# Two attention and expert layers on one core: where in a step the attention weights meet the values

## The chip, the cores and the metric

The kernel runs on one core of one Trainium2 chip. The metric is the device time of one execution in microseconds; the median of three runs before the change is 853.45 us (847.71 to 855.01). A lower time is better.

## The reference

There are 32 batches of 128 tokens with 128 features, and as many rows of a context. Two layers follow one another, each of them

```python
x = x + xattn(layernorm(x), ctx, ctx)     # 16 heads of 8 features; softmax over 128 context rows
x = x + moe(layernorm(x))                 # 8 experts, the 2 best by softmax of a gate; gated product, then down
```

The attention part computes, for each batch and head, `probs = softmax(q @ k.T * scale)` and `out = probs @ v`, joins the heads and multiplies by an output matrix. All arithmetic of the reference is in float32.

## The kernel before, in words

Each layer has an attention stage (`attention`, from line 170) and an experts stage. The change touches the attention stage alone; both layers run the same code.

The stage is a software pipeline over `STEPS`, n = 0 to 39. In step n, batch n gets its scores, batch n−3 its exponentials, batch n−4 its weighted values, batch n−5 its normalised outputs, batch n−6 its projection, and later batches their choice of experts. Every engine has the same loop written out by hand (`on_tensor`, `on_scalar`, `on_vector`, `on_gpsimd`, `on_sync`); an engine runs its instructions strictly in the order of its text and waits on semaphores (`wait_ge`) that other engines raise. Four batches are a chunk: the next chunk's keys (step n with n % 4 = 0), token transposes (1), queries (2) and values (3) are computed between them.

The 16 heads are four groups of four (`GROUPS`, `QUADS`). One group of a batch fills one bank of PSUM with 128 x 512 numbers. There are two banks for scores (`bank_s`) and two for transposed scores (`bank_st`), so the groups are taken in two pairs, and a step has two halves, each with one pair:

- `scores` (L646): scores of a group, two matmuls a half. VectorE takes each row's maximum from them (`maximum`, L1018, tile MX).
- The maxima of batch n−1 are transposed (`transpose_maxima`, L673), copied to MT by ScalarE (L926) and stored by a DMA of the SP queue (`store_shift`) as one row of the tile QD; SP waits for MT there with everything that is queued behind it.
- `transposed_scores` (L660) for batch n−3 computes scores minus maxima, with keys on the partitions. ScalarE takes `exponentials` of a group (L861) into E[:, g].
- `weigh` (L667) multiplies the exponentials of one group with the values VA into `bank_o`, in 8 records of the profile for a group. ScalarE copies the finished sums of a batch to OS (L941), TensorE transposes them (`transpose_sums`, L680), and VectorE divides by the sum of the weights (RD and ON, L1256 to L1271).
- ON is transposed (`transpose_outputs`, L676), copied to ONT (L930) and projected (`project`, L706). L688 are gate logits, L696 to L699 the ranks for the choice of experts, L608 the transposes of the context (first layer only), L616 the keys, L624 the token transposes, L629 the queries, L635 the values.

E is a single tile with four groups. `exponentials(m, g)` therefore waits until `weigh(m - 1, g)` has been done:

```python
act.wait_ge(st_done, 4 * m + g + 1)
need(act, pv_done, 4 * m - 3 + g if m else 0)
```

TensorE's halves begin with the waits `max_done, 4 * n` and `exp_done, 4 * min(n - 3, B)` (first half) and `max_done, 4 * n + 2` and `exp_done, 4 * (n - 3) + 2` (second half). Before the change, TensorE weighs groups 2 and 3 of batch n−4 in the first half of step n, and groups 0 and 1 of batch n−3 at the end of its second half. On the PE side there are no due times or costs; the order of the text is the schedule.

After the steps, POOL scatters the tokens to their experts' regions (L541), and the experts stage starts.

Of the kernel before, what the change touches and what calls it, by code (L numbers as in the profile page):

```python
# [19 lines left out]
GROUPS = HEADS // QUADS  # L20
SLOT = 32
ONES = 3 * HD
CHUNK = 4
# [12 lines left out]
def need(engine, semaphore, count):  # L36

    if not isinstance(count, int) or count > 0:
        engine.wait_ge(semaphore, count)


def build_program(nc, t):
# [9 lines left out]
    with ExitStack() as ctx:  # L52
# [112 lines left out]
        def sem(name):  # L165
            if name not in shared:
                shared[name] = ctx.enter_context(nc.semaphore(name))
            return shared[name]

        def attention(layer, place, gate, gate_b, w_low, w_high, bias, dw, KD, split, shifts, exp_out, tables_ready, pads_in, scattered, gate_in, gu_in,  # L170
# [83 lines left out]
            qh_ready, v_ready = sem("qh_ready"), sem("v_ready")  # L254
            kl_ready, ql_ready = sem("kl_ready"), sem("ql_ready")
            s_done, max_done, mt_done, mt_ready = sem("s_done"), sem("max_done"), sem("mt_done"), sem("mt_ready")
            st_done, exp_done, pv_done, os_ready = sem("st_done"), sem("exp_done"), sem("pv_done"), sem("os_ready")
            ot_done, rd_ready, on_ready = sem("ot_done"), sem("rd_ready"), sem("on_ready")
            ont_done, ont_ready, out_done, x_done = sem("ont_done"), sem("ont_ready"), sem("out_done"), sem("x_done")
            bvt_done, bvt_ready, b_done, bias_ready = sem("bvt_done"), sem("bvt_ready"), sem("b_done"), sem("bias_ready")  # L260
# [47 lines left out]
            def x_count(n):  # L308
                return sum(uses_x_bank(k) for k in range(n + 1))
# [19 lines left out]
            def is_batch(n):  # L329
                return 0 <= n < B  # L330

            def by_head(a):
                return a.rearrange("p (i k) -> p i k", i=QUADS)
# [269 lines left out]
            def on_tensor(pe):  # L603
# [60 lines left out]
                def weigh(m, g):  # L664
                    f, e = g // 2, g % 2
                    for i in range(QUADS):
                        mm = nc.tensor.matmul(bank_o[SLOT * i:SLOT * i + SLOT, P * f:P * f + P],  # L667
                                              VA[:, m // CHUNK % 2, m % CHUNK, QUADS * g + i, :], E[:, g, i, :],
                                              start=(e == 0), stop=(e == 1))
                    mm.then_inc(pv_done, 1)  # L670
# [7 lines left out]
                def transpose_sums(k):  # L678
                    for f in range(2):
                        mm = nc.tensor.transpose(bank_ot[:, P * f:P * f + P], OS[:, k % 2, f, :], ident[:])  # L680
                    mm.then_inc(ot_done, 1)
# [45 lines left out]
                for n in STEPS:  # L727
                    c, r = n // CHUNK + 1, n % CHUNK
                    mid, ahead = is_batch(n), c < NCH
                    back, sums, tail = is_batch(n - 3), is_batch(n - 4), is_batch(n - 5)  # L730
# [45 lines left out]
                        nc.tensor.matmul(bank_x[:, 2 * P + EXPERTS:2 * P + 2 * EXPERTS], XN2[:, 1, 0:D], gate[:],  # L776
                                         start=True, stop=True).then_inc(folded, 1)
                    if sums:
                        weigh(n - 4, 2)
                        weigh(n - 4, 3)  # L780
                    if ahead and r == 0 and layer == 0:
                        transpose_context(c)
                    if ahead and r == 2:
# [9 lines left out]
                    if sums:  # L793
# [2 lines left out]
                        pe.wait_ge(mt_ready, min(n, B))  # L796
                        need(pe, ont_ready, n - 4)
                        transpose_sums(n - 4)
                    if back:
                        if n == 3:  # L800
                            pe.wait_ge(bias_ready, 1)
                        if r == 3:
                            pe.wait_ge(v_ready, (n - 3) // CHUNK + 1)
                        weigh(n - 3, 0)
                        weigh(n - 3, 1)
                    if n == 0:
                        pe.wait_ge(gate_ready, 1)
                        pe.wait_ge(o_params, 48)
# [8 lines left out]
            def on_scalar(act):  # L817
# [40 lines left out]
                def exponentials(m, g):  # L858
                    act.wait_ge(st_done, 4 * m + g + 1)
                    need(act, pv_done, 4 * m - 3 + g if m else 0)  # L860
                    nc.scalar.activation(E[:, g, :, :], by_head(bank_st[g % 2][:]), ACT.Exp, scale=scale).then_inc(exp_done, 1)  # L861
# [53 lines left out]
                for n in STEPS:  # L915
                    c, r = n // CHUNK + 1, n % CHUNK
                    back, sums, tail, ahead = is_batch(n - 3), is_batch(n - 4), is_batch(n - 5), c < NCH
                    if back:
                        exponentials(n - 3, 0)
                        exponentials(n - 3, 1)  # L920
                    if is_batch(n - 1):
                        act.wait_ge(mt_done, n)
                        need(act, shift_in[(n - 1) % 2], 16 * ((n - 1) // 2))
# [3 lines left out]
                    if tail:  # L927
                        act.wait_ge(ont_done, n - 4)
                        need(act, out_done, x_count(n - 2) + 1 if is_batch(n - 7) else 0)
                        nc.scalar.activation(ONT[:, (n - 5) % 2, :], bank_ot[:, 3 * P:4 * P], ACT.Copy).then_inc(ont_ready, 1)  # L930
                    if n == 3:
                        act.wait_ge(turned_done, 1)
                        nc.scalar.activation(turned, bank_x[:, 0:2 * P].rearrange("p (f k) -> p f k", f=2), ACT.Copy).then_inc(turned_ready, 1)
# [45 lines left out]
            def on_vector(dve):  # L979
# [371 lines left out]
                low_weights(3)  # L1351

            return on_sync, on_gpsimd, on_tensor, on_scalar, on_vector, None

        def experts(place, tables_ready, pads_in, scattered, layer, w_high, w_low, dw, bias, params_read, low_ready, weigh_choices, early):
# [454 lines left out]
```

## Time and profile before

| | before |
|---|---|
| median of 3 runs | 853.45 us |
| profiled execution | 852.2 us |
| its span | 850.5 us |
| mean granted TensorE clock | 0.871 |
| PE busy (matmul) | 703.1 us, 83% |
| DVE busy | 620.5 us, 73% |
| ACT busy | 494.1 us, 58% |
| POOL busy | 427.6 us, 50% |
| L667, weighing, PE | 2048 records, 90.2 us |
| L861, exponentials, ACT | 256, 138.6 us |
| L1018, maxima, DVE | 256, 164.3 us |

The span is from the first to the last instruction. Matmuls are pipelined: a record lasts longer than the distance between two starts, so lengths on TensorE are best read from starts. A busy share is a mean over stages that have different limits. The attention stages lie at about 16 to 247 us and 460 to 698 us.

### The profile page before, as it was taken

What the parts mean: (1) busy time and instruction counts of PE and PEld (TensorE: products, weight loads), DVE (VectorE), ACT (ScalarE), POOL (GpSimd) and SP (SyncE); (2) the same over time, 40 slices, a digit from 0 to 9 for tenths busy, and PEclk for the clock granted to TensorE, in tenths of its full rate; (3) what the DMA queues carried; (4) which work ended last, traced back from release to release, by engine and by line L of the source; (5) the groups of instructions that cost most, each with busy time, mean ns of one, the idle gap of its engine ahead of it and who ended that gap; (6) DMA issues with size and microseconds to landing.
All of it is one profiled execution on the core that took longest, in us unless ns stands there. A gap on an engine that the chain in (4) does not pass through costs nothing.

```text
span 850.5 us, 21337 instructions
## 1 busy us (share of the span) xinstructions
PE 703.1 (83%) x5758; PEld 538.6 (63%) x5758; DVE 620.5 (73%) x1975; ACT 494.1 (58%) x1297; POOL 427.6 (50%) x531
## 2 busy tenths in 40 slices
PE   4899999998409999999983898899998707999960
PEld 2556565555309999999981555465554507999960
DVE  5557888897777877777757858888898773555536
ACT  3367777765606666666654346577775714666644
POOL 5623566676752333433342323367767672566650
PEclk8579999996759999999995559999998857999995
DMA  7677677663721222121116555656555322333329
GB/s 205 181 207 214 182 206 197 169 184 94 253 66 46 65 78 58 52 56 54 51 33 180 167 150 147 166 158 192 165 155 140 97 67 61 83 86 90 89 59 289
DMA packets 95055, 110.42 MB, mean 130 GB/s; under 512 B 13367, under 2 KB 70007, under 8 KB 94583
## 3 DMA queue, kind: packets, MB, share of 16 engines
q1 hardware_dynamic: 84414, 85.11, 36.3%
q0 software_dynamic: 9984, 23.41, 8.9%
q8 instruction: 53, 0.87, 0.4%
q10 hardware_dynamic: 544, 0.53, 0.4%
q14 instruction: 60, 0.49, 0.2%
HBM read 61.63 MB, written 47.88 MB: 129 GB/s over the span
## 4 chain that ended last, share of the span: by engine, by line
PE 68%; DVE 13%; issue 7%; POOL 5%; ACT 4%; DMA 3%; ACTq 1%; SPq 0%; DVEq 0%; POOLq 0%
PE bank L1464 16%; PE bank L1479 11%; PE bank L660 7%; PE bank L646 6%; PE bank L667 6%; PE bank L1486 5%; DVE MX_L L1018 4%; POOL sorted_rows L541 4%; PE bank L629 2%; PE bank L616 2%; PE bank L1470 2%; PE bank L688 2%; PE bank L635 2%; ACT E_L L861 2%; PE bank L624 1%
## 5 line engine op out<-in xcount | busy, mean ns | idle before, releaser
L1431 POOL DMA_INDIRECT results<-Y_F,index x144 | 139.3, 968 | 184.3 <-ACT Y_F L1512 143.8
L1018 DVE TENSOR_REDUCE MX_L<-bank 128x4 f32<-128x512 f32 x256 | 164.3, 683 | 59.2 <-PE bank L646 58.2
L861 ACT ACTIVATE E_L<-bank 128x512 f32<-128x512 f32 x256 | 138.6, 594 | 60.3 <-PE bank L660 59.2
L541 POOL DMA_INDIRECT sorted_rows<-XN,IDX_L x128 | 129.5, 1012 | 42.0 <-issue 31.9
L1479 PE MATMUL bank<-dw_L,HT_F 102*128 (+2 forms) x864 | 121.3, 276 | 2.6 <-ACT HT_F L1517 2.6
L1479 PEld LDWEIGHTS bank<-dw_L,HT_F 102*128 102x128 f32 (+2 forms) x864 | 108.3, 192 | 7.0 <-issue 3.6
L1464 PE MATMUL bank<-w_high_L,XH_F 128*128 x288 | 104.9, 364 | 2.9 <-DVE XL_F L1537 2.3
L660 PE MATMUL bank<-QD,KC 97*128 97x512 f32 x256 | 103.5, 489 | 1.8 <-ACT E_L L861 1.3
L646 PE MATMUL bank<-BIG 32*128 32x512 f32 x256 | 72.1, 555 | 30.9 <-DVE MX_L L1018 17.1
L1464 PE MATMUL bank<-w_high_L,XL_F 128*128 x288 | 92.3, 321 | 0.0
L1464 PE MATMUL bank<-w_low_L,XH_F 128*128 x288 | 92.2, 320 | 0.0
L667 PE MATMUL bank<-E_L,VA_L 128*32 128x128 f32 x2048 | 90.2, 298 | 0.0
L1537 DVE TENSOR_TENSOR XL_F<-bank,XH_F 128x128 fp32r<-128x128 f32 x144 | 41.2, 286 | 60.4 <-ACT XH_F L1501 60.4
L549 POOL TENSOR_TENSOR BIG<-BIG,head_mask 128x512 fp32r<-128x512 f32 (+1 forms) x43 | 57.6, 1341 | 53.7 <-issue 46.3
L646 PEld LDWEIGHTS bank<-BIG 32*128 32x128 f32 x256 | 27.4, 203 | 82.0 <-DVE MX_L L1018 41.8
L1517 ACT ACTIVATE HT_F<-bank 102x512 f32<-102x512 f32 (+1 forms) x144 | 70.9, 492 | 12.7 <-PE bank L1486 12.7
L1501 ACT ACTIVATE XH_F<-bank 128x128 fp32r<-128x128 f32 x144 | 40.0, 278 | 64.8 <-PE bank L1470 64.7
L1486 PE MATMUL bank<-ident,H_F 128*102 128x128 f32 (+1 forms) x432 | 71.4, 274 | 1.1 <-DVE H_F L1565 1.1
L1552 DVE TENSOR_TENSOR GS_F<-bank,bias 128x408 f32<-128x408 f32 x72 | 41.9, 583 | 38.1 <-PE bank L1464 37.4
L1512 ACT ACTIVATE Y_F<-bank 128x128 f32<-128x128 f32 x144 | 40.0, 278 | 48.7 <-PE bank L1479 48.5
L660 PEld LDWEIGHTS bank<-QD,KC 97*128 97x128 f32 x256 | 42.2, 207 | 37.0 <-issue 33.2
L667 PEld LDWEIGHTS bank<-E_L,VA_L 128*32 128x32 f32 x2048 | 52.0, 116 | 20.2 <-issue 14.1
(191 smaller groups left out, 1449.8 us busy)
## 6 DMA issues: line engine op xcount, KB each, us to landing
k_rows_L<-BIG SPq DMA_DIRECT2D x48, 256.0 KB, 4.1
KC<-k_rows_L SPq DMA_DIRECT2D x16, 768.0 KB
q_rows_L<-BIG SPq DMA_DIRECT2D x48, 256.0 KB
QD<-q_rows_L SPq DMA_DIRECT2D x128, 96.0 KB
XG_F<-sorted_rows SPq DMA_DIRECT2D x144, 65.0 KB
R_last<-results SPq DMA_DIRECT2D x4, 1024.0 KB, 9.8
R<-results SPq DMA_DIRECT2D x7, 512.0 KB, 4.9
bias<-in_L_biasB SPq DMA_DIRECT2D x1, 3264.0 KB
```

Source lines behind the costliest of these rows:

```text
L541: pool.indirect_dma_start(sorted_rows[layer], bass.IndirectOffsetOnAxis(IDX[:, choice, b:b + 1], 0), XN2[:, b, :], None).then_inc(scattere ...
L549: nc.gpsimd.tensor_tensor(KHD[:, c % 2, quads, :], KH[:, c % 2, :].bitcast(F32).unsqueeze(1).to_broadcast([P, size, NT]), head_mask[:, qua ...
L646: nc.tensor.matmul(bank_s[g % 2][:], QH[rows, c % 2, tokens], KHD[rows, c % 2, :, tokens], start=True, stop=True).then_inc(s_done, 1)
L660: nc.tensor.matmul(bank_st[g % 2][:], KC[:, c % 2, g, P * (m % CHUNK):P * (m % CHUNK) + P], QD[:, h % 2, g, :, P * (m % 2):P * (m % 2) + P ...
L667: mm = nc.tensor.matmul(bank_o[SLOT * i:SLOT * i + SLOT, P * f:P * f + P], VA[:, m // CHUNK % 2, m % CHUNK, QUADS * g + i, :], E[:, g, i, ...
L861: nc.scalar.activation(E[:, g, :, :], by_head(bank_st[g % 2][:]), ACT.Exp, scale=scale).then_inc(exp_done, 1)
L1018: V.tensor_reduce(MX[:, n % 2, QUADS * g:QUADS * g + QUADS], by_head(bank_s[g % 2][:]), AX_X, ALU.max, negate=True).then_inc(max_done, 1)
L1431: pool.indirect_dma_start(results[layer], bass.IndirectOffsetOnAxis(index[:, n:n + 1], 0), Y[:, n % 4, :], None).then_inc(y_out[n % 4], 16)
L1464: mm = nc.tensor.matmul(bank[:, 0:W], x[:, r, :], w[:, i, e, :], start=(k == 0), stop=(k == 2))
L1479: mm = nc.tensor.matmul(bank_y[u][:, 0:D], HT[0:K, u, j, :], dw[0:K, e, j, :], start=(j == 0), stop=(j == tiles - 1))
L1486: mm = nc.tensor.transpose(bank_ht[0:F, P * j:P * j + P], H[:, v, F * j:F * j + F], ident[:])
L1517: nc.scalar.activation(HT[0:F, v, :, :], bank_ht[0:F, 0:tiles * P].rearrange("p (j k) -> p j k", j=tiles), ACT.Copy).then_inc(ht_ready, 1)
```

## The change

TensorE weighs all four groups of batch n−4 in the first half of step n, where it weighed groups 2 and 3 alone. The weighing of groups 0 and 1 at the end of the second half is gone; the wait for the values' copies (`v_ready`) moves with it, and a wait for the OS copy of the batch before is written ahead of it. On ScalarE, exponentials 0 and 1 of a step come after the copies of MT and ONT instead of ahead of them. Nothing else differs.

```diff
@@ on_tensor, first half of step n
                     if sums:
-                        weigh(n - 4, 2)
-                        weigh(n - 4, 3)
+                        if n % CHUNK == 0:
+                            pe.wait_ge(v_ready, (n - 4) // CHUNK + 1)
+                        need(pe, os_ready, n - 4)
+                        for g in range(GROUPS):
+                            weigh(n - 4, g)
@@ on_tensor, end of the second half
-                    if back:
-                        if n == 3:
-                            pe.wait_ge(bias_ready, 1)
-                        if r == 3:
-                            pe.wait_ge(v_ready, (n - 3) // CHUNK + 1)
-                        weigh(n - 3, 0)
-                        weigh(n - 3, 1)
+                    if n == 3:
+                        pe.wait_ge(bias_ready, 1)
@@ on_scalar, start of the step
-                    if back:
-                        exponentials(n - 3, 0)
-                        exponentials(n - 3, 1)
                     if is_batch(n - 1):
...
                         nc.scalar.activation(ONT[:, (n - 5) % 2, :], bank_ot[:, 3 * P:4 * P], ACT.Copy).then_inc(ont_ready, 1)
+                    if back:
+                        exponentials(n - 3, 0)
+                        exponentials(n - 3, 1)
```

## Rows read from the trace of the kernel before

**Rows 1.** Windows: start:end, length, busy per engine (instructions), clock, DMA share, GB/s.

```profile
55.00:200.00 145.00, 134.86 (x1351) 84.39 (x1355) 122.64 (x400) 102.63 (x255) 88.20 (x111) 0.99 0.67 188
513.00:650.00 137.00, 122.64 (x1228) 75.78 (x1221) 121.99 (x406) 93.58 (x235) 83.67 (x107) 0.99 0.62 170
```

**Rows 2.** Waits of PE: two of 55 to 222 us, then whole span.

```profile
PE bank L646 <- ACT E_L L861: 4.9, 12, 1.5
PE bank L646 <- DVE MX_L L1018: 3.5, 6, 1.1
...
PE bank L680 <- ACT OS_L L941: 1.2, 2, 0.7
```

**Rows 3.** Timeline of PE, one r=3 step: start, us, engine, line, operation.

```profile
108.78 0.50 PE L646 MATMUL bank<-BIG 32*128 32x512 f32 x2 [0.24 <-issue]
...
110.32 0.65 PE L667 MATMUL bank<-E_L,VA_L 128*32 128x128 f32 x16
110.98 0.49 PE L646 MATMUL bank<-BIG 32*128 32x512 f32 x2
...
112.29 0.64 PE L667 MATMUL bank<-E_L,VA_L 128*32 128x128 f32 x16
112.86 1.16 PE L635 MATMUL bank<-wv_L,CT 128*128 128x128 f32 x8
113.95 0.50 PE L646 MATMUL bank<-BIG 32*128 32x512 f32 x2
```

**Rows 4.** Timeline of PE, the steps beside it: r=2, then r=0 and r=1.

```profile
102.52 0.50 PE L646 MATMUL bank<-BIG 32*128 32x512 f32 x2
...
104.96 0.64 PE L667 MATMUL bank<-E_L,VA_L 128*32 128x128 f32 x16
...
106.59 0.50 PE L646 MATMUL bank<-BIG 32*128 32x512 f32 x2
...
116.64 0.50 PE L646 MATMUL bank<-BIG 32*128 32x512 f32 x2
...
119.59 0.50 PE L646 MATMUL bank<-BIG 32*128 32x512 f32 x2
...
121.19 0.64 PE L667 MATMUL bank<-E_L,VA_L 128*32 128x128 f32 x16
122.26 0.50 PE L646 MATMUL bank<-BIG 32*128 32x512 f32 x2 [0.43 <-ACT E_L L861]
```

**Rows 5.** Timeline of ACT over the same steps.

```profile
105.67 0.38 ACT L941 ACTIVATE OS_L<-bank 128x256 f32<-128x256 f32 x1 [0.80 <-PE bank L667]
...
107.56 1.08 ACT L861 ACTIVATE E_L<-bank 128x512 f32<-128x512 f32 x2 [0.17 <-PE bank L660]
...
109.75 1.09 ACT L861 ACTIVATE E_L<-bank 128x512 f32<-128x512 f32 x2 [0.35 <-PE bank L660]
110.72 0.25 ACT L926 ACTIVATE MT_L<-bank 16x128 fp32r<-16x128 f32 x1
110.88 0.25 ACT L930 ACTIVATE ONT_L<-bank 128x128 f32<-128x128 f32 x1
...
121.05 1.07 ACT L861 ACTIVATE E_L<-bank 128x512 f32<-128x512 f32 x2
```

**Rows 6.** Windows, columns as in rows 1: the first halves of steps 11, 19, 28, 30, 32 and 33.

```profile
85.48:88.75 3.27, 2.18 (x25) 1.36 (x26) 3.13 (x17) 1.91 (x6) 1.08 (x2) 1.00 0.00 0
131.01:134.09 3.08, 2.19 (x25) 1.36 (x26) 3.05 (x9) 2.28 (x7) 2.61 (x4) 1.00 0.13 43
182.60:185.11 2.51, 2.19 (x26) 1.36 (x26) 2.34 (x10) 2.21 (x7) 1.92 (x4) 1.00 0.96 273
192.74:197.51 4.77, 2.41 (x28) 1.50 (x29) 4.33 (x19) 1.92 (x6) 3.80 (x6) 1.00 0.32 103
207.63:210.74 3.11, 3.11 (x30) 2.26 (x26) 2.33 (x14) 1.38 (x4) 1.20 (x3) 0.50 0.08 27
212.71:214.39 1.68, 1.66 (x22) 1.12 (x22) 1.44 (x11) 1.47 (x4) 0.73 (x1) 1.00 0.98 420
```

**Rows 7.** Timeline of POOL at 222 us.

```profile
222.04 1.04 POOL L541 DMA_INDIRECT sorted_rows<-XN,IDX_L  x1 [1.46 <-DVE XN L1200]
```

## The prediction, as it was put on record

> **What bounds the kernel now.** I read the stages first [rows 1]: in both attention stages (55 to 200 us and 513 to 650 us) TensorE (PE) is busy 93% and 90% of the time at the full granted clock, with VectorE (DVE) at 85% and 89% and ScalarE (ACT) at 71% and 68%. So TensorE is the bound there, with VectorE close behind. The chain of waits says the same: in these stages it is mostly TensorE's lines in program order. Then I read what TensorE waits for [rows 2]: ScalarE's exponentials, 4.9 us in 12 waits, VectorE's maxima, 3.5 us in 6, and never a DMA. Over the whole kernel its transposes of the sums (L680) waited 1.2 us for the copy OS.
>
> Last I read TensorE's own order for four steps, since every step has **two halves**, each starting with two scores matmuls (L646). The first half starts when all exponentials and all maxima of the step before are done; the second when the first two exponentials and maxima of its own step are done. In step 7, 11, 15... (I call them r=3, by step modulo 4) the first half is 110.98 − 108.78 = 2.20 us and the weighing (L667, two groups of heads, 0.57 us) starts 1.54 us into it; the second half, with the values matmuls, is 2.97 [rows 3]. The halves of the other steps are, first and second: r=0, 2.69 and 2.95; r=1, 2.67 and 2.47; r=2, 4.07 and 2.19 [rows 3, 4]. A round of four steps is 22.2 us.
>
> **What each edit costs.** *The weighing moved.* Groups 0 and 1 go from the end of the second half of one step to the first half of the next, ahead of groups 2 and 3. No instruction is added: the same 0.57 us leaves every second half and enters every first half. But E, the tile of exponentials, exists once: `exponentials(n-3, 0)` may not write group 0 before `weigh(n-4, 0)` has read it (its wait on pv_done). Before, that reading was over in the preceding half, so the first exponential started as soon as its scores were there. In the changed kernel it is issued after scores, transposed scores, two transposes and the projection of the same half. The new path inside a first half, counted from the start of the weighing: group 0 is read after 0.65 − 0.285 = 0.36 us (a pair's busy time less the issue of its second group) [rows 3]; ScalarE starts 0.07 after such an end (104.96 + 0.64 to 105.67) [rows 4, 5]; two exponentials take 1.08; TensorE follows 0.14 later (109.75 + 1.09 to 110.98) [rows 3, 5]. That is **1.65 us**. Until now 0.66 us lay between the start of the weighing and the end of the half. What covers the path is the weighing of groups 0 to 3, 1.14 us, and nothing else, except in r=0 of the first layer (transposes of the context, 2.69 − 1.54 − 0.57 = 0.58) and in r=2 (queries, 106.59 − 104.96 − 0.57 = 1.06).
>
> First halves after: r=3: 1.54 + 1.65 = 3.19 (+0.99). r=1: its three rank matmuls put the weighing at 121.19 − 119.59 = 1.60 [rows 4], 3.25 (+0.58). r=0: TensorE's work, 1.54 + 1.14 + 0.58 = 3.26 (+0.57). r=2: 2.44 + 1.14 + 1.06 = 4.64 (+0.57), against 2.44 + 1.65 = 4.09 for the path.
>
> Second halves after: they cannot end before exponentials 2 and 3, which depend on this half's own matmuls. The row for that floor is r=2, which has no extra matmuls: the exponentials start 0.97 into it, end at 2.05, and the next half starts at 2.19 [rows 4, 5]. So r=1 falls to 2.19 (−0.28), r=2 gains nothing, r=3 becomes 2.40 (−0.57), r=0 2.38 (−0.57). What is late next, then, is exponentials 2 and 3, and they take back half of what r=1 would save. An undisturbed round: +2.71 − 1.42 = **+1.3 us**.
>
> *Where VectorE already holds the second half back.* Some r=3 first halves are longer than 2.20, because VectorE's statistics and its choice of experts delay the maxima: 3.27 and 3.08 in the rows, with 1.1 and 0.9 us in which TensorE is idle at the end [rows 6]. There the new wait runs beside the old one, and the addition is 0.99 less that idle time, not below nothing.
>
> *ScalarE's order.* The copies of the maxima (MT) and of the outputs (ONT) are 0.16 us apart and 0.25 long [rows 5]. They now precede the exponentials. Their input is there 1.5 us into the half and they end at 1.9, while group 0 is read at 1.90: they fill the time in which the exponentials may not start anyway, 0. In r=1 ScalarE is busy with older copies until 1.46 us into the half (121.05 − 119.59) [rows 4, 5], just early enough. Without this cover they would cost 0.3 us a step, 18 us in all. MT is also what the SP queue waits for, before it stores the shift row and what is queued behind it (loads of the diagonal, of keys and queries). It comes about 0.4 us sooner; TensorE never waits for one of these DMAs [rows 2], so 0. I also looked for a gain from OS: the sums can be overwritten only in the next first half now, where TensorE once waited for OS in the second. That is at most the 1.2 us of [rows 2]; I count 0.
>
> The Trainium skill, Perfetto Trace Analysis, "Matmuls", advises that evacuation of one PSUM group should overlap the next group's matmuls, which speaks for this edit; by that rule alone the sum would be −1.2 us.
>
> *The added waits* (`v_ready` and `os_ready` for batch n−4) are for events a whole step old; 0. The bound from above is a late OS copy, 0.4 us, in a step or two.
>
> **The sum, first layer.** Steps 6 to 27: r=2, six times +0.57 = 3.4. r=1, five times (0.58 − 0.28), and 0.3 more in step 9, which has no rank matmuls = 1.8. r=0, nothing. r=3, six times (0.99 − 0.57) = 2.5, less 2.9 for idle time that is already there = −0.4. Steps 28 to 33 have no extra matmuls, so hardly anything comes back in their second halves. Steps 28 to 30 (2.51 and 4.77 stand for them) have about 0.35 us of idle time: +0.65 each. Steps 31 and 32 run at the half clock, where the added pair is 1.0 us: +1.0 each. Step 33 has no idle time (1.68): +0.98 [rows 6]. The second halves of 30 to 32 give back 1.1, by estimate (0.6 for the one wholly at the half clock, where 1.0 us leaves and the exponentials keep 0.4 of it, half of that for the two partly in it); step 34 adds 0.2 (the ONT copy before its exponentials). Together +4.0. The ramp, steps 3 to 5 at the half clock: two pairs leave second halves, one enters a first half, the last round's copies meet the gate: −0.5. Layer 0: 3.4 + 1.8 − 0.4 + 4.0 − 0.5 = **+8.3**. After step 34 the scatters on POOL follow one another (the first waited 1.46 for VectorE's slots [rows 7]), so the lateness is passed on one to one.
>
> **Second layer.** The same, but more halves wait for VectorE (it is busy 89%, and adds experts' rows) and r=0 has no context transposes, so +0.5 against −0.57. Two r=0 and two r=3 steps are VectorE's alone. r=2 2.9, r=1 1.8, r=0 −1.1, r=3 +0.5, end +4.0, ramp 0: **+8.1**. The experts stages do not change.
>
> The sum is +16.4 us. The profiled execution took 852.2 us (span 850.5), 1.3 below the median of 853.45: 852.2 + 16.4 = 868.6; I say **869 us**.
>
> **Rivals.** *1. VectorE takes the wait over (no change).* For: it is busy 89% in the second layer [rows 1]; a late first half leaves its queue behind by less. If all of 131 to 200 us and most of 513 to 650 are paced by VectorE, only steps 5 to 14 of layer 0 (+3.5), some of layer 1 (+1.3) and the two ends after 200 and 650 us (+2 each) are left: +9, 861 us. Against: between VectorE's two groups of maxima there is idle time in most halves; with 85 to 89% of a 5.55 us step, 4.8 us of work, it fits into 5.9. The Trainium skill, Perfetto Trace Analysis, "Matmul Optimizations", asks for matmuls that are issued back to back in batches, which one block of all groups is; by that alone the change costs nothing, 852 us, and its chance is in this rival's.
>
> *2. Faster: the exponentials stay hidden.* The place is the first halves in which TensorE waits for VectorE: there 0.57 us more of TensorE's work costs nothing, while the second half before or after is 0.57 shorter. If no exponential were late, the gain is the smaller of 0.57 and the idle time: 3.1 us in layer 0, 4.5 in layer 1, 7.6 in all, 845 us. It decides at an idle time of 0.99 us at the end of a first half; of the halves in rows 6 only one has that.
>
> *3. The clock falls.* In layer 0 the granted clock fell to the half level (1.2 GHz) after the half of 192.74 to 197.51, in which TensorE worked 2.41 of 4.77 us [rows 6]. Steps 29 and 30 get 0.6 us more of idle time, layer 1 has a similar place at 548 us. The half of 3.11 us at the half clock holds no more work than one with 2.19 busy at the full one, so a third of such time is lost; 13 us more in each layer at the half clock would cost about 5 each: 879 us. Against: in stretches with 10% idle time the rows grant 0.99 [rows 1], and an undisturbed round will have 10%.
>
> **How the numbers follow.** Forecast 0.72, rival 1 0.16, rival 2 0.06, rival 3 0.06. The low end is rival 1 with two microseconds less, 858; the high end is the clock case, 879, which also covers the copies of MT and ONT if ScalarE is late in half of the steps (+9). About a tenth is left out. Two of the three runs shown are 7 us apart, so 1% is about what can be told from no change. Over 1% slower is over 862 us: forecast and rival 3, 0.78. Within 1%: 0.16. Faster by more than 1%: 0.06.
>
> **What would show it.** The same 2048 weighing records, now in rows of x32 in first halves only. r=3 first halves near 3.2 us, r=1 near 3.25, and TensorE's wait "L646 <- ACT E" up from 12 waits to some 40 with 0.5 us each. Second halves of r=3 and r=0 near 2.4. ScalarE's exponentials waiting for L667, not for L660, in the first half. The prediction is wrong if r=3 first halves stay below 2.8, if second halves do not shrink, or if the stages outside attention move.

## The result, and the profile after

The changed kernel takes **895.13 us** (median of 4 runs, 890.21 to 897.54) against 854.23 for the kernel before on the same chip: ratio 1.0545, 95% interval 1.0486 to 1.0604. The forecast was 869, its range ended at 879. The sign was right; the loss is 41 us instead of the 16 of the sum. In some executions a kernel is over 1.5% slower than its fastest, at a lower granted clock: medians are over all executions, ratios leave those out.

The profiled run took 890.2 us (span 888.5, mean granted clock 0.843, against 850.5 and 0.871). From its page: the span, section 1, and the granted clock in 40 slices of 22 us.

```profile
span 888.5 us, 21351 instructions
...
PE 714.5 (80%) x5758; PEld 560.7 (63%) x5758; DVE 617.4 (69%) x1975; ACT 501.9 (56%) x1297; POOL 427.2 (48%) x531
...
PEclk9579999876556999999996579899976766999995
```

The waits of PE over the whole span (us, times, longest), which answer to [rows 2]:

```profile
PE bank L646 <- ACT E_L L859: 37.8, 54, 2.4
...
PE bank L696 <- DVE CHI_L L1167: 25.0, 10, 6.2
PE bank L646 <- DVE MX_L L1016: 13.6, 10, 2.3
...
PE bank L680 <- ACT OS_L L939: 1.0, 2, 0.5
```

TensorE now waits for exponentials in 54 places instead of 26 (37.8 us, before 9.5), and for the ranks (L696) in 10 instead of 8. Its wait for OS is what it was.

The timeline of PE in an undisturbed r=0 and r=1 step, then one of ACT in the same halves. They answer to [rows 4, 5]:

```profile
70.42 0.50 PE L646 MATMUL bank<-BIG 32*128 32x512 f32 x2
...
71.63 0.40 PE L706 MATMUL bank<-wo_slots_L,ONT_L 128*128 128x136 f32 x2
71.96 1.08 PE L667 MATMUL bank<-E_L,VA_L 128*32 128x128 f32 x32
72.97 0.66 PE L608 MATMUL bank<-ident,C_L 128*128 128x128 f32 x4
73.74 0.50 PE L646 MATMUL bank<-BIG 32*128 32x512 f32 x2
...
75.94 0.50 PE L646 MATMUL bank<-BIG 32*128 32x512 f32 x2
...
77.48 1.08 PE L667 MATMUL bank<-E_L,VA_L 128*32 128x128 f32 x32
79.26 0.49 PE L646 MATMUL bank<-BIG 32*128 32x512 f32 x2 [0.70 <-ACT E_L L859]
```

```profile
71.91 0.27 ACT L921 ACTIVATE MT_L<-bank 16x128 fp32r<-16x128 f32 x1 [0.35 <-PE bank L676]
72.08 0.25 ACT L925 ACTIVATE ONT_L<-bank 128x128 f32<-128x128 f32 x1
72.51 1.08 ACT L859 ACTIVATE E_L<-bank 128x512 f32<-128x512 f32 x2 [0.17 <-PE bank L667]
```

All four groups are weighed in one row of x32 in the first half, ScalarE's exponentials are released by that weighing, and in a step without extra matmuls TensorE then stands idle for 0.70 us. That is the forecast mechanism. Now the windows (columns as in [rows 1]): the two stages, steps 6 to 21 of the first layer, a clean r=2 first half (step 14), the same half in step 22 and in step 26, steps 22 to 30 of both layers, and the end of the first layer's attention.

```profile
55.00:200.00 145.00, 128.57 (x1251) 85.71 (x1243) 107.84 (x349) 98.08 (x235) 76.39 (x97) 0.93 0.62 174
513.00:650.00 137.00, 114.23 (x1135) 74.89 (x1135) 109.26 (x339) 89.02 (x217) 70.45 (x90) 0.94 0.58 163
58.20:151.44 93.24, 82.39 (x857) 55.04 (x858) 72.16 (x231) 67.60 (x163) 48.80 (x62) 1.00 0.71 201
104.78:109.29 4.51, 4.51 (x51) 2.99 (x52) 2.47 (x10) 2.51 (x7) 3.62 (x5) 1.00 0.92 300
...
151.44:159.09 7.65, 7.65 (x50) 5.17 (x50) 3.41 (x10) 2.62 (x7) 6.78 (x9) 0.55 0.48 140
180.85:189.19 8.34, 8.34 (x52) 5.27 (x52) 3.38 (x14) 3.25 (x8) 5.75 (x8) 0.50 0.13 42
151.44:217.28 65.84, 57.40 (x473) 38.12 (x474) 46.95 (x167) 36.84 (x89) 38.96 (x49) 0.76 0.46 124
627.26:689.83 62.57, 53.99 (x468) 35.56 (x469) 46.31 (x163) 36.23 (x88) 38.88 (x49) 0.79 0.48 130
205.00:245.00 40.00, 35.30 (x278) 23.21 (x280) 23.42 (x108) 22.46 (x49) 20.55 (x29) 0.54 0.42 143
```

The same half takes 4.51 us at the full clock and 7.65 or 8.34 near the half one (1.2 GHz), with TensorE busy throughout. This had not been in the sum. Steps 22 to 30 of the kernel before, in the same two places:

```profile
147.86:200.55 52.69, 46.92 (x473) 29.23 (x473) 47.53 (x167) 35.91 (x89) 38.93 (x49) 0.97 0.57 162
602.32:654.09 51.77, 46.19 (x469) 28.69 (x468) 46.86 (x164) 35.43 (x88) 38.46 (x49) 0.98 0.57 162
```

By length and clock of these rows, an estimate, steps 22 to 30 hold some 32 and 26 us at the half level after the change, and 3 and 2 before it. But the idle time alone does not say when it falls: steps 6 to 21 of the first layer, with TensorE 12% idle, ran at 1.00 for 93 us.

**Where the 38.0 us of span went**, by the starts of the first halves in both traces: 0.8 before step 0 of layer 0; steps 0 to 5, 0.0; steps 6 to 21, +2.8; **steps 22 to 30, +13.2**; from step 31 to layer 1's first half, +6.2, where the last steps run at the half clock. Layer 1: steps 0 to 5, −1.3; 6 to 21, +3.3; **22 to 30, +10.8**; the rest +2.3. The experts stages did not move.

In step 25 of both layers something else is new. In the first, PE's timeline, then DVE's, then POOL's:

```profile
173.56 0.40 PE L706 MATMUL bank<-wo_slots_L,ONT_L 128*128 128x136 f32 x2
175.53 0.19 PE L696 MATMUL bank<-CH_L,not_earlier 128*128 128x32 bf16 x1 [1.57 <-DVE CHI_L L1167]
...
175.69 1.94 PE L667 MATMUL bank<-E_L,VA_L 128*32 128x128 f32 x32
```

```profile
173.17 0.19 DVE L1150 SCALAR_TENSOR_TENSOR CC_L<-RUN_L,CC_L 128x32 f32<-128x32 f32 x1
173.39 1.82 DVE L1161 TENSOR_TENSOR CH_L<-CC_L 128x32 bf16<-128x32 f32 x1
175.24 0.22 DVE L1167 TENSOR_TENSOR_SCAN CHI_L<-keep,CH_L 128x32 bf16<-128x32 f32 x1
```

```profile
173.25 1.89 POOL L549 TENSOR_TENSOR BIG<-BIG,head_mask 128x1024 fp32r<-128x1024 f32 x1 [2.13 <-issue]
```

VectorE's CH took 1.82 us where it takes 0.22 in other steps, and ended 0.07 after GpSimd's masking (L549) did. In the kernel before, L549 of this step began after CHI had started; it met the maxima, which read the banks and kept their 1.26 us:

```profile
165.87 0.23 DVE L1169 TENSOR_TENSOR_SCAN CHI_L<-keep,CH_L 128x32 bf16<-128x32 f32 x1
166.01 1.26 DVE L1018 TENSOR_REDUCE MX_L<-bank 128x4 f32<-128x512 f32 x2
166.22 1.89 POOL L549 TENSOR_TENSOR BIG<-BIG,head_mask 128x1024 fp32r<-128x1024 f32 x1 [2.83 <-issue]
```

The ranks wait 1.57 us for it, and everything behind them in TensorE's queue waits too: the weighing, and now behind the weighing the exponentials. In layer 1 it is CHI, 1.81 us, with a wait of 1.33.

The second layer has the same collision once more, in step 9, where VectorE adds the experts' rows to the tokens (L1034, four operations, 1.27 us in all before the change):

```profile
543.94 2.90 DVE L1034 SCALAR_TENSOR_TENSOR X<-R,weight,X 128x128 f32<-128x128 f32 x4
544.71 1.98 POOL L549 TENSOR_TENSOR BIG<-BIG,head_mask 128x1024 fp32r<-128x1024 f32 x1 [0.58 <-issue]
548.60 0.51 PE L646 MATMUL bank<-BIG 32*128 32x512 f32 x2 [2.17 <-DVE MX_L L1016]
```

The maxima come late, TensorE waits 2.17 us for them (before 0.23), the first half lasts 4.79 us instead of 2.42, and the r=2 first half behind it falls to the half clock (7.65). In the kernel before, L549 began here 0.28 us after the four operations had ended.

### The profile page after: what moved, and what is told of

It is laid out like the page before. It is cut to its first block, busy times and chain, and to the rows that moved or that the text cites. A ratio compares the mean times of both kernels' runs of the same rounds, so it can differ in the third digit from the quotient of the medians.

```text
span 888.5 us, 21351 instructions
## 1 busy us (share of the span) xinstructions
PE 714.5 (80%) x5758; PEld 560.7 (63%) x5758; DVE 617.4 (69%) x1975; ACT 501.9 (56%) x1297; POOL 427.2 (48%) x531
## 4 chain that ended last, share of the span: by engine, by line
PE 68%; DVE 10%; issue 7%; ACT 6%; POOL 5%; DMA 3%; ACTq 1%; SPq 0%; DVEq 0%; POOLq 0%
PE bank L1462 15%; PE bank L1477 11%; PE bank L660 9%; PE bank L646 7%; PE bank L667 6%; PE bank L1484 5%; ACT E_L L859 4%; POOL sorted_rows L541 3%; PE bank L629 3%; DVE MX_L L1016 2%; PE bank L688 2%; PE bank L1468 2%; PE bank L616 2%; PE bank L706 2%; PE bank L635 2%
## 5 line engine op out<-in xcount | busy, mean ns | idle before, releaser
L646 PE MATMUL bank<-BIG 32*128 32x512 f32 x256 | 73.7, 563 | 55.5 <-ACT E_L L859 37.8
L660 PE MATMUL bank<-QD,KC 97*128 97x512 f32 x256 | 110.4, 518 | 3.6 <-ACT E_L L859 2.5
L646 PEld LDWEIGHTS bank<-BIG 32*128 32x128 f32 x256 | 29.2, 207 | 108.5 <-DVE MX_L L1016 59.0
L667 PE MATMUL bank<-E_L,VA_L 128*32 128x128 f32 x2048 | 85.2, 318 | 0.0
L549 POOL TENSOR_TENSOR BIG<-BIG,head_mask 128x512 fp32r<-128x512 f32 (+1 forms) x43 | 57.6, 1341 | 44.7 <-issue 37.1
L660 PEld LDWEIGHTS bank<-QD,KC 97*128 97x128 f32 x256 | 45.0, 220 | 40.9 <-issue 32.8
L667 PEld LDWEIGHTS bank<-E_L,VA_L 128*32 128x32 f32 x2048 | 62.9, 127 | 9.3 <-issue 2.8
```

The lines of the kernel that those rows point to most:

```text
L549: nc.gpsimd.tensor_tensor(KHD[:, c % 2, quads, :], KH[:, c % 2, :].bitcast(F32).unsqueeze(1).to_broadcast([P, size, NT]), head_mask[:, qua ...
L646: nc.tensor.matmul(bank_s[g % 2][:], QH[rows, c % 2, tokens], KHD[rows, c % 2, :, tokens], start=True, stop=True).then_inc(s_done, 1)
L660: nc.tensor.matmul(bank_st[g % 2][:], KC[:, c % 2, g, P * (m % CHUNK):P * (m % CHUNK) + P], QD[:, h % 2, g, :, P * (m % 2):P * (m % 2) + P ...
```

## Experiments

"First halves" are given as r=3, r=0, r=1, r=2 of undisturbed rounds; they were 2.20, 2.69, 2.67, 4.07 before and are 3.33, 3.32, 3.39, 4.50 after. Ratios are to the kernel before on the same chip, with the 95% interval. The runs were on several chips, on which the kernel before took 842.85 to 854.23 us, so kernels of different experiments are compared by ratio. Halves, waits and stretches of steps are from one profiled execution each.

### Which edit holds the exponentials back

**e1_act_only**: the kernel before, with only ScalarE's order changed.

```diff
-                    if back:
-                        exponentials(n - 3, 0)
-                        exponentials(n - 3, 1)
 ... copies of MT and ONT
+                    if back:
+                        exponentials(n - 3, 0)
+                        exponentials(n - 3, 1)
```

> The kernel before with ScalarE's reordering alone: the copies MT and ONT ahead of exponentials 0 and 1; TensorE as before. My prediction counted this edit at nothing under cover and at 0.3 us a step without it. Read from rows: the transposed outputs are there 1.5 us into a first half, so exponentials start at about 1.9 and the half ends near 3.1 us in place of 2.20 (r=3), 2.69 (r=0), 2.67 (r=1), while second halves keep their length. Theory W (waits): about +1.7 us a round of four steps, 14 rounds, +20 us, 874 us. Theory C (waits and then the clock): the added idle time also lets the granted clock fall in the second part of each stage, 890 us or more. If the order costs only what the prediction said, the time is below 858 us.

874.42 us, ratio 1.0351 (1.0279 to 1.0424). First halves 3.02, 3.02, 3.02, 4.07. Its ACT timeline in an r=0 step:

```profile
113.94 0.27 ACT L923 ACTIVATE MT_L<-bank 16x128 fp32r<-16x128 f32 x1 [0.88 <-PE bank L676]
114.12 0.25 ACT L927 ACTIVATE ONT_L<-bank 128x128 f32<-128x128 f32 x1
114.28 1.05 ACT L861 ACTIVATE E_L<-bank 128x512 f32<-128x512 f32 x2
```

ScalarE waits 0.88 us for the transposes before it may start what it could have done at once. The order alone costs 3.5%, with every undisturbed round 1.5 us longer.

**e2_pe_only**: the changed kernel with the old order on ScalarE (the diff of e1 reversed).

> The kernel before with TensorE's move alone: all four groups weighed in the first half, ScalarE's order as before (exponentials 0 and 1 first, then MT and ONT). The first exponential still waits for weigh(n-4, 0), so first halves of r=3 are 3.3 us as in the changed kernel. Both theories: the same time as the changed kernel, 890 to 900 us; MT comes 1.3 us later, which the SP queue has room for. If ScalarE's order is what costs in the changed kernel, this one is near 860 us.

883.8 us, ratio 1.042 (1.0316 to 1.0523). First halves at 3.32 as in the full change; the rank waits of 1.57 and 1.34 are there too. Each edit alone costs most of the whole: the two hide one another.

**h1_no_dependence** and **h2_no_dependence_order**: TensorE's order of the change, with a constant tile weighed instead of E, so that exponentials wait for no weighing (the weighted values are left out). h1 has the old order on ScalarE, h2 the new one.

```diff
-    VA[:, m // CHUNK % 2, m % CHUNK, QUADS * g + i, :], E[:, g, i, :],
+    VA[:, m // CHUNK % 2, m % CHUNK, QUADS * g + i, :], ones[:],
-                    need(act, pv_done, 4 * m - 3 + g if m else 0)
```

> TensorE's order as in the change, ScalarE's as before, and the weighing multiplies the values with a constant tile in place of E, so that the exponentials wait for no weighing (this leaves the weighted values out of the computation). Theory E (the single tile E makes the exponentials late): an r=3 first half is TensorE's own work, 1.54 + 1.14 = 2.7 us in place of 3.33, r=0 of layer 0 3.3, r=1 2.75, r=2 4.5; second halves 2.2. That is a round of 22.1, as before: ratio 0.99 to 1.01 unless the clock falls. Theory B (the block of all groups in one place is the cost): 1.04 to 1.05 as with TensorE's move alone.

> As h1, with ScalarE's order of the change: copies MT and ONT first. In the run with this order alone, first halves were 3.02 us without any dependence on the weighing. So here too r=1 and r=3 first halves are 3.0 to 3.1 us, not 2.7 and not 3.3: the two edits hide one another, and either one alone holds the exponentials back. Ratio 1.02 to 1.035. If ScalarE's order costs nothing, as my prediction had it, this run is like h1.

h1: 855.56 us, ratio 1.0114 (1.003 to 1.0197); first halves 2.55, 3.14, 2.65, 4.50, second halves 2.20, a round of 21.6 us, 0.6 less than before. What is left of its loss lies in rank waits and falls of the clock (steps 22 to 30 of layer 0, 60.7 us against 52.7; steps 6 to 21 of layer 1, 104.0 against 98.5). h2: 876.96 us, 1.0399 (1.0313 to 1.0485), first halves back at 3.02. So the block of 32 matmuls adds nothing to an undisturbed round by itself; its reading of E does, and without that ScalarE's order takes its place.

**e4_early**: all four groups weighed right behind the transposed scores, old order on ScalarE.

```diff
+                    if sums:                      # directly behind the transposed scores
...
+                        for g in range(GROUPS):
+                            weigh(n - 4, g)
... groups 0 and 1 at the end of the second half, 2 and 3 behind the projection: gone
```

> All four groups in one place as in the change, but at an earlier place of the first half: right behind the transposed scores, ahead of the transposes and the projection; ScalarE's order as before. The first group is read 1.58 us into the half in place of 2.03, so exponentials end at 2.75 and an r=3 first half is about 2.9 us in place of 3.3, r=0 3.3, r=1 2.95, r=2 4.5; second halves 2.2. A round is 22.4 us, against 22.2 before and 23.3 in the changed kernel. Both theories: idle time is nearly as before, so the clock holds too, 856 to 864 us. If batching all groups in one place is itself the cost, it stays above 880 us.

872.84 us, ratio 1.036 (1.0276 to 1.0444): missed. The halves did what was expected (2.87, 3.09, 2.87, 4.40, a round of 22.15 us, 0.07 less than before). The rest was lost to rank waits in both layers and to the clock in layer 1, where steps 6 to 21 took 111.2 us (before 98.5), some 40 of them at the half level (before 12).

### The clock

**e3_filler**: the changed kernel with two unused matmuls (fillers) between the second and third group of the weighing, in first halves without extra matmuls.

```diff
+  if g == 1 and not (ahead and (r == 2 or (r == 0 and layer == 0))):
+      filler(2)     # matmul(bank_o[:, 2P:3P], ident, ones)
```

> The changed kernel with two more matmuls of 128 columns (0.27 us each, results unused) between the second and the third group of the weighing, in those first halves whose end is idle on TensorE (all but r=2, and r=0 of layer 0). They do not lengthen the path of the exponentials. Theory C: the granted clock stays full from about 55 us to the end of the stage and again in layer 1, so that added work makes the kernel faster: 870 to 878 us. Theory W: nothing changes or the matmuls cost a little, 893 to 900 us.

885.54 us, ratio 1.0471 (1.0377 to 1.0566): missed by 8 us, and its interval overlaps with that of the changed kernel (1.0486 to 1.0604), so the time alone does not show a gain. But step 22 is clean. Its window:

```profile
148.88:153.38 4.50, 4.50 (x51) 2.98 (x51) 3.31 (x10) 2.50 (x7) 3.82 (x6) 1.00 0.73 221
```

4.50 us at clock 1.00 where the changed kernel needs 7.65. In layer 0 this half fell in all three traces with the changed order on TensorE and 0.70 us gaps in both r=3 and r=1 (the changed kernel, e2 and j1, 7.65 to 7.70), and in none of those that fill them: e3, f2 and j2 with unused matmuls (4.50 to 4.51), f1 with projection and ranks, which take 0.70 down to 0.21 in step 21 (4.50). So the fall there depends on TensorE's idle time in the halves before. The same gaps in layer 1 brought no fall in step 22 of the changed kernel (4.50), so they do not always bring one. The rank wait in step 25 (1.56) stayed, and half clock behind it. That pointed to the ranks.

**f1_rank_last**: projection and ranks behind the weighing in ranking steps. **f2_rank_last_filler**: the same with fillers, and one more before the sums' transposes in idle second halves.

```diff
-                    if uses_x_bank(n): ...
+                    if uses_x_bank(n) and not (groups_at(n, 3) and sums): x_bank_work()
 ... weighing
+                    if uses_x_bank(n) and groups_at(n, 3) and sums: x_bank_work()
```

> The changed kernel, but in the steps that rank the choice of experts the projection and the rank matmuls (L706, L696 to L699) come behind the weighing, so that their wait for VectorE's CHI no longer stands ahead of weigh and so of the exponentials. Theory Q (queue): in the changed kernel this wait, new in step 25 (1.57 and 1.33 us), holds the exponentials back; first half of step 25 falls from 5.4 and 4.9 us to about 3.4, those of 29 and 30 by 0.5 to 1 each, and the clock falls behind step 25 disappear in part: 4 to 12 us less than the changed kernel, ratio to before 1.03 to 1.05. Theory P (the wait of the exponentials in every round is nearly all): no change, 1.05.

> The kernel f1 with unused matmuls of 0.27 us in the idle places: two between the second and third group of the weighing, and one ahead of the transposes of the sums in second halves with idle time. Theory C (the fallen clock is half of the loss): the clock stays full up to step 29 in both layers, the rounds stay at 23.3 us, and what is left over before is 6 to 8 us of waits a layer: ratio 1.015 to 1.03. Theory P: like f1 or slower.

f1 ran at 864.58 to 898.63 us in six runs, with granted clocks of 0.875 to 0.821; its ratio of 1.0222 (1.0143 to 1.0302) rests on two of them, 864.58 and 867.44. By itself it decides little: one program can be 34 us apart by the clock it is granted. f2: 868.83 us, 1.0284 (1.0214 to 1.0354), with full clock in steps 6 to 30 of both layers.

**f3_before_filler**: the kernel before, with fillers only where it waits for VectorE. The control for f2.

```diff
+  if n in (29, 30):                             # ahead of projection and ranks
+      filler(2 if n == 29 else 8)
...
+  filler(({11: 3, 19: 3, 27: 1, 28: 1, 29: 1} if layer == 0 else
+          {7: 3, 8: 2, 11: 4, 12: 5, 19: 2, 27: 1, 28: 1, 29: 1}).get(n, 0))
```

> The kernel before, with unused matmuls where TensorE waits for VectorE (steps 11, 19, 27 to 30 of layer 0; 7, 8, 11, 12, 19, 27 to 30 of layer 1). The order of everything else is that of before. Theory C: the half clock behind steps 12 and 30 (3.4 and 13.7 us of it in the trace of before) goes away, 3 to 6 us faster than before, ratio 0.993 to 0.996. Theory P: no gain, or up to 2 us slower where a matmul is not covered.

841.22 us, ratio 0.9954 (0.9914 to 0.9993). Unused work gains half a per cent, just outside the noise: the falls in step 12 of layer 1 and in step 30 are gone.

**f4_before_ramp**: the kernel before with fillers ahead of the second layer and in its first steps.

```diff
+                    filler(34)       # and 3, 6, and 4 in the first halves of steps 1 and 2 of layer 1
```

> The kernel before, with unused matmuls in front of layer 1 alone: 34 during TensorE's 9.5 us wait for the normalised tokens, 9 around the first queries, and four in each first half of steps 1 and 2. Theory C: steps 0 to 6 of layer 1 run at the full clock in place of 1.2 GHz; they took 51.7 us from 462.0 to 513.7 in the trace of before, and are worth about 10 us less, ratio 0.985 to 0.992. Theory P, or if the idle time left in steps 0 to 2 is still too much: no change, within 2 us.

856.81 us, ratio 1.0113 (1.0075 to 1.0151): missed. Three windows over the start of its second layer:

```profile
455.00:463.00 8.00, 6.09 (x47) 5.23 (x47) 6.32 (x28) 2.97 (x3) 1.43 (x3) 1.00 0.27 85
463.00:466.00 3.00, 0.77 (x6) 0.36 (x4) 2.31 (x10) 0.00 (x0) 1.41 (x3) 1.00 0.69 165
471.00:476.00 5.00, 4.76 (x20) 4.05 (x21) 4.96 (x10) 0.93 (x4) 1.39 (x1) 0.50 0.65 198
```

The first fillers did hold the clock at 1.00 up to step 0, where the kernel before is at 0.50. It fell at 466 us, after three microseconds in which TensorE worked 0.77, waiting for VectorE. From there the fillers of steps 1 and 2 only made the slow halves longer (step 1: 4.88 against 3.17 us), though TensorE is busy 95% of the last window. That explains no more than 3 us in the profiled execution; more of its loss is half clock in steps 6 to 21 of both layers, where nothing was changed.

### The wait for the ranks

**j1_mask_after_ranks**: the changed kernel, where GpSimd's masking waits in ranking steps until CHI is written. **j2** adds e3's fillers.

```diff
+                    if c < NCH and r == 1:
+                        for g in groups_at(n, 3):
+                            pool.wait_ge(picking[g % 2], PICK_OPS * (g // 2) + FIRST + 11)
                     if c < NCH and r > 0:
                         split_heads(c, slice(0, 2) if r == 1 else slice(r, r + 1))
```

> The changed kernel, where GpSimd's multiplication of the keys by the heads' mask (L549, 1.89 us) waits in the ranking steps until VectorE has written CHI. Theory H: the rank wait of step 25 (1.57 and 1.33 us) is VectorE's small operation CH or CHI, 0.22 us in other steps and 1.82 in this one, held while L549 runs beside it. Then all eight CH and CHI are 0.22 us, the wait is gone in both layers, step 26 of layer 0 loses the fall that follows it, and the time is 878 to 888 us (the fall in step 22 of layer 0 stays). Rival R: the ranks are late because TensorE comes earlier and VectorE's queue is longer; then the wait stays at 1.3 or more and the time at 890 to 897.

> The same with two unused matmuls between the second and third group of weighing in the first halves. Theory H with the clock: no fall in step 22, none in 25 to 27, both stages like the kernel with the ranks behind the weighing and fillers (191.7 and 197.4 us from the first step to step 31), but without that kernel's 0.5 us in each ranking step: 864 to 870 us. Rival R: the rank wait and the half clock behind it stay, 880 to 888 us.

j1: 890.0 us, ratio 1.0486 (1.0351 to 1.0621), 2 us above what was expected. Its DVE timeline in step 25, and POOL's:

```profile
173.17 0.21 DVE L1164 TENSOR_TENSOR CH_L<-CC_L 128x32 bf16<-128x32 f32 x1
173.41 0.23 DVE L1170 TENSOR_TENSOR_SCAN CHI_L<-keep,CH_L 128x32 bf16<-128x32 f32 x1
173.55 1.26 DVE L1019 TENSOR_REDUCE MX_L<-bank 128x4 f32<-128x512 f32 x2
```

```profile
173.77 1.89 POOL L549 TENSOR_TENSOR BIG<-BIG,head_mask 128x1024 fp32r<-128x1024 f32 x1 [2.86 <-DVE CHI_L L1170]
```

Step 25's held operation and rank wait are gone in both layers; the maxima run beside L549 at their old length. This settles the cause of the wait: the rival (TensorE is simply early) falls. But the time is not told from that of the changed kernel. The first halves of steps 22 and 26 of layer 0 still fell (7.69 and 7.66 us), against the expectation for step 26, and more fell in layer 1. Three r=2 first halves there:

```profile
600.72:608.42 7.70, 7.70 (x50) 4.97 (x50) 3.66 (x10) 2.61 (x7) 6.85 (x10) 0.56 0.59 176
628.08:635.79 7.71, 7.71 (x51) 4.99 (x51) 3.70 (x10) 2.62 (x7) 6.84 (x9) 0.56 0.46 132
655.46:663.15 7.69, 7.69 (x50) 5.03 (x50) 5.04 (x16) 3.00 (x8) 6.81 (x10) 0.56 0.46 139
```

j2: 877.79 us, ratio 1.0364 (1.0236 to 1.0491). Steps 22 to 30 take 56.4 us in each layer (after 65.8 and 62.6, before 52.7 and 51.8). It missed its 864 to 870: the ramp (steps 0 to 5) and the last steps stayed at the half clock, and the collision in step 9 of layer 1, which this wait does not cover since nothing is ranked there, is in its trace (2.89 us).

**j3_early_mask**: e4 with j1's wait.

> All groups weighed right behind the transposed scores, the old order on ScalarE, and GpSimd's mask behind CHI. Theory H: this kernel's rank waits and the falls after them (872.8 us before) came from held operations: 850 to 862 us. Rival R: 868 to 876 us.

845.41 us, ratio 0.9965 (0.9915 to 1.0016), against 1.036 (1.0276 to 1.0444) without the wait: one line on GpSimd is worth some 4% here. The two profiled executions are 12.8 us apart, 7.3 of it in steps 6 to 30 of layer 1, where e4 has a held CHI in all four ranking steps and halves that fall behind them. The first layer takes 179.3 us to step 31, before 184.4; 4.9 of the difference are its steps 0 to 5.

### A faster version

**h3_mixed**: f3 with e4's placement in steps 4 to 23 of layer 0. **j4_mixed_all**: the same in steps 4 to 27 of both layers, with j1's wait.

```diff
+                def early(n):
+                    return layer == 0 and n < 24      # j4: return n < 28
```

> A candidate: the kernel before with the unused matmuls of f3_before_filler, and in steps 4 to 23 of layer 0 all four groups weighed right behind the transposed scores (the place of e4_early), where rounds were 22.15 us and steps held back by VectorE 0.8 us shorter. In the trace of e4_early steps 6 to 21 of layer 0 took 88.9 us against 90.5. Expected: 1.5 to 3 us less than f3_before_filler, ratio to before 0.990 to 0.994. If the clock falls in these steps, it is slower than before.

> The fastest kernel so far (unused matmuls in the idle places, early weighing in steps 4 to 23 of the first layer) with early weighing in steps 4 to 27 of both layers and GpSimd's mask behind CHI. Theory H: no rank waits, so the second layer gains as the first did, 826 to 836 us. Rival R: rank waits and falls in the second layer, 840 to 860 us.

h3: **835.41 us**, ratio **0.9885** (0.9818 to 0.9953), faster than the kernel before and the changed one; from f3 its interval does not tell it. j4: 847.29 us, 0.9968 (0.9913 to 1.0024). Its first layer is the fastest seen (178.2 us to step 31; steps 6 to 30 take 141 us, in h3 too), but in layer 1 the clock fell in steps 10, 13 and 14 (an r=2 first half of 8.13 us), and it missed. Step 9 of layer 1 has the collision of the changed kernel again: 2.90 us for the four operations, first half 4.80.

## Why the prediction was right or wrong

**The path through E: right.** The exponentials start 0.55 us after the weighing does (71.96 to 72.51), forecast 0.43, which makes first halves 3.33 for r=3 and 3.39 for r=1 instead of 3.19 and 3.25. For r=2, 4.50, forecast 4.64; for r=0, 3.32, forecast 3.26. h1 shows that with the old order on ScalarE this dependence is the cause; in the full change either edit would have been enough (h2 keeps 3.02).

**Second halves: their floor was right and two of them mis-sized.** All are 2.20; I had kept 2.40 and 2.38 for r=3 and r=0. An undisturbed round costs +1.1 us, forecast +1.3. From step 6 to 21 of layer 0 the change costs 2.8 us; my terms give 3.5 for it.

**ScalarE's order at nothing: right under its cover.** The forecast named the cover and 18 us without it; e1 lost 3.5% by this alone, 32 us, with 0.38 us a step in undisturbed rounds instead of 0.3, and the clock on top.

**The added waits and OS: right, 0.** **Stages outside attention: unmoved**, as said.

**Rivals 1 and 2 did not happen.** VectorE did not take the wait over: waits for its maxima fell from 17.1 to 13.6 us, though the one in step 9 of layer 1 grew. The rule of matmuls in back-to-back batches (the Trainium skill, Perfetto Trace Analysis, "Matmul Optimizations") got its one block of 32, and h1 shows that block neutral in an undisturbed round (21.6 us, before 22.2); it doesn't decide where the block's operand is what another engine waits to overwrite.

**The step that failed is the one that left the clock out of the sum (rival 3, with a chance of 0.06 and 5 us a layer).** I dismissed it because stretches with 10% idle time were granted 0.99 in [rows 1]. After the change, the first stage has TensorE busy 128.57 of 145 us, 11% idle, and 0.93: the mean idle share of a stage doesn't decide whether the clock holds. Rival 3 was too small as well. It had 13 us more at the half clock in each layer; steps 22 to 30 alone have some 28 and 24 us more. It took a third of such time for lost; in the halves in which TensorE is busy throughout, 4.51 to 7.65 and 8.34, it is 41 to 46%. Steps 22 to 30 came out 13.2 and 10.8 us longer, where the sum had some 3 for each layer.

The idle time of an undisturbed round now stands as gaps of 0.70 us at the end of the r=3 and r=1 first halves, 0.82 at the end of the r=2 second half and 0.38 at that of r=1, where it was 0.43 in an r=1 first half and 0.24 behind r=2. The Trainium skill, TensorE: Matmul & The Clock Gate, "A second HAM failure mode: psum-queue depth-cycling", tells of short idle times between groups of matmuls that make the clock swing. The traces agree in step 22 of layer 0, which fell with these gaps and not with fillers in them, at a price of 3.15 us (7.65 against 4.50); but the same gaps stood through 93 us at 1.00 before that. Single long waits do not settle it either. Step 26 of layer 0 fell behind the rank wait of step 25, but in j1 without that wait too (7.66); step 10 of layer 1 fell behind the 2.17 us of step 9, and in e3 as well (8.33), but not in f2 and j2 (4.51 and 4.50), which have the same long half of 4.80 us before it.

**A second mechanism was missing: an operation that another engine holds up.** I had costed the ranks as three matmuls that never wait in r=1, and took VectorE's operations at their old lengths. The later schedule moved GpSimd's masking onto VectorE's CH and CHI, and onto L1034 in layer 1. The cost is more than the 1.57 us: I looked at what waits behind the weighing, and not at what waits ahead of it in the same queue.

**How the two share the loss.** By ratio, fillers alone took 1.0545 to 1.0471 (e3) and j1's wait alone to 1.0486; neither is told from the changed kernel by time. Both together give 1.0364 (j2). In the traces, steps 22 to 30 took 65.8 and 62.6 us in the two layers, 62.8 and 59.4 in e3, 64.1 and 63.2 in j1, and 56.4 in both layers in j2, so the wait is worth 6.4 and 3.0 us there once fillers hold the clock and next to nothing without them. What remains, 2.8% in f2 and 3.6% in j2, is more than the 1.9% forecast, and the kernel before gains from fillers too. On one chip, with fillers on both sides, f2 is 27.6 us (3.3%) behind f3, where the sum has 16.4; of the 11 beyond it, 5 are ramp steps and another 5 f2's own later ranks. By j2 the order costs some 4%, 19 us beyond the sum. The largest part of that lies in steps 6 to 21 of layer 1 (103.2 us, f3 93.5), with step 9's collision and some 14 us of half clock. I can place it there; I have not tested it.

**Open:** which pattern of idle time makes the clock fall (j4 fell against expectation), whether keeping L549 off L1034 in step 9 would have saved the clock behind it, and why one program, f1, ran at 864.58 to 898.63 us.

## What to carry to other kernels

When a consumer of a single-buffered tile moves later, follow the chain from its read to the next write, and read both what is queued behind it and what is ahead of it: every wait there now stops the producer too. The mean idle share of a stage does not rule a clock fall out: 10.5% idle went with 0.99 here and 11% with 0.93. List the gaps that TensorE will have in each repeat, and any single long wait; a pair of unused matmuls in such a gap is a cheap test, read from the granted clock and not from the time alone. And look where GpSimd's long operations will fall against VectorE's small ones: 0.1 us of shift decided here, and one wait set it right in the steps that it covered.

## What the runs showed of the hardware

- These VectorE operations with two inputs in SBUF don't run beside GpSimd's L549: 1.82 us for CH and 1.81 for CHI instead of 0.22, CH ending 0.07 us after L549, and 2.90 for the four of L1034 instead of 1.27; maxima, whose input is in PSUM, keep their 1.26. In steps 13, 17 and 21 of layer 0 the change escaped it since CHI started 0.1 us earlier than L549. The Trainium skill, GPSIMD Engine Reference, "1. Specifications", names contention with VectorE instructions that have two SBUF inputs; the trace agrees.
- The same first half at the full and the half clock: 4.50 and 7.65 to 8.34 us. What went before a fall differs: in step 21 of the changed kernel TensorE was busy 4.50 of 5.58 us, and the clock fell in step 22; in f4 it was busy 0.77 of 3 us just before.
- Unused matmuls raised the granted clock: in steps 22 to 30 of layer 0 from 0.76 to 0.83 (e3), and from 0.74 in j1 to 0.96 in j2. The kernel before gained half a per cent from them (0.9954).
